# A decoder layer on one core: products of zeros in TensorE's idle places at the seams, and a finer wait of the down projection

**Profiler page.** How to read it: one execution, slowest core, us unless ns; L and a number is a source line. 1 busy time by engine, 2 the same in 40 slices (tenths; PEclk the granted TensorE clock), 3 DMA queues, 4 the chain that set the end, 5 groups by cost and what they waited for, 6 DMA issues and landing times. The chain is left out here.

```text
span 1442.9 us, 30108 instructions
## 1 busy us (share of the span) xinstructions
PE 1375.4 (95%) x9786; PEld 1082.1 (75%) x9786; DVE 1023.6 (71%) x2975; ACT 814.2 (56%) x2099; POOL 499.5 (35%) x802
## 2 busy tenths in 40 slices
PE   6899999999999998879999999999996999999998
PEld 5788888888888886479999999999984444444443
DVE  5566776667766664367777767776764899889995
ACT  3577677666777676343443344434431666666665
POOL 5677777777777775110000000010000111111110
PEclk9899999999999998989999999999998999999998
DMA  7667666666666768178756655566425311221111
GB/s 217 159 151 179 168 176 170 171 169 171 171 170 171 179 163 215 39 214 211 221 182 201 209 187 177 189 221 194 158 94 172 121 65 65 73 80 65 65 65 44
DMA packets 110380, 220.44 MB, mean 153 GB/s; under 512 B 12833, under 2 KB 44049, under 8 KB 110321
## 3 DMA queue, kind: packets, MB, share of 16 engines
q1 hardware_dynamic: 110320, 219.70, 53.5%
HBM read 132.61 MB, written 28.31 MB: 112 GB/s over the span
## 5 line engine op out<-in xcount | busy, mean ns | idle before, releaser
L372 ACT ACTIVATE sa_probs<-sa_scores,sa_neg_max 112x224 f32<-112x224 f32 x256 | 116.2, 454 | 63.8 <-DVE sa_neg_max L503 63.8
L503 DVE CUSTOM_DVE_ANT_0 sa_scores<-sa_scores,sa_mask 112x224 f32<-112x224 f32 (+1 forms) x512 | 151.5, 366 | 0.3
L288 POOL TENSOR_TENSOR sa_probs<-sa_probs,sa_rsums 112x896 f32<-112x896 f32 x64 | 107.5, 1680 | 98.7 <-DVE sa_rsums L509 98.7
L43 POOL TENSOR_TENSOR rs_tmp<-mean_var,newton 112x2 f32<-112x2 f32 x32 | 6.3, 196 | 388.7 <-DVE mean_var L1220 383.3
L1625 ACT ACTIVATE ff_gate<-ff_gate_psum,ff_scale_gate 128x512 f32<-128x512 f32 x112 | 74.3, 688 | 99.4 <-PE ff_gate_psum L1824 92.1
L513 DVE COPY sa_probs_t<-sa_turned 112x336 f32<-112x336 f32 x128 | 64.3, 502 | 89.0 <-PE sa_turned L690 89.0
L1824 PE MATMUL ff_gate_psum<-ff_gate_w,ff_y_t 128*128 128x512 bf16 x448 | 116.2, 382 | 5.3 <-DMA ff_up_w<-w_ternary 5.3
L1830 PE MATMUL ff_up_psum<-ff_up_w,ff_y_t 128*128 128x512 bf16 x448 | 115.9, 381 | 0.0
L43 POOL TENSOR_TENSOR tile_tmp<-tile_mean_var,tile_newton 128x1 f32<-128x1 f32 x28 | 5.3, 189 | 316.7 <-DVE tile_mean_var L1670 258.1
L1850 PE MATMUL ff_down_psum<-ff_down_w,ff_h_t 128*128 128x512 bf16 x448 | 104.0, 386 | 3.9 <-ACT ff_h_t L1635 1.7
L1346 PE MATMUL ca_bank<-ca_pt_hi,ca_ctx_hi 125*128 125x224 f32 x384 | 106.3, 277 | 1.5 <-DVE ca_pt_lo L1265 1.5
(11 more groups left out here) (181 smaller groups left out, 4237.0 us busy)
## 6 DMA issues: line engine op xcount, KB each, us to landing
sa_stacked<-sa_parts SPq DMA_DIRECT2D x512, 112.0 KB, 2.2
ca_ctx_t_raw<-in_context_t SPq DMA_DIRECT2D x32, 750.0 KB, 7.8
ca_ctx_raw<-in_context SPq DMA_DIRECT2D x32, 750.0 KB
sa_w_raw<-in_w_pieces SPq DMA_DIRECT2D x16, 768.0 KB, 5.2
ca_w_piece<-in_w_pieces SPq DMA_DIRECT2D x16, 768.0 KB, 5.0
x_in<-in_x SPq DMA_DIRECT2D x16, 448.0 KB, 4.0
sa_x_res<-in_x SPq DMA_DIRECT2D x16, 448.0 KB, 4.7
x<-sa_x_out SPq DMA_DIRECT2D x16, 448.0 KB, 5.7
```

The source lines that it names most:

```text
L288: nc.gpsimd.tensor_tensor(probs[gp][:, :, 0:2 * T], probs[gp][:, :, 0:2 * T], late, ALU.mult)
L372: nc.scalar.activation(probs[gp][:, h, 0:2 * T], scores[0:T, h, 0:2 * T], ACT.Exp, scale=-1.0, bias=neg_max[gp][:, G + h:G + h + 1], accum ...
L503: last = nc.vector.tensor_tensor_reduce(block, block, rows, -1.0, -MASKED, ALU.add, ALU.min, neg_max[gp][:, n:n + 1])
```

**Old kernel.**

| what | number |
|---|---|
| time, median of 3 runs | 1444.72 us (1444.43 to 1445.41) |
| the profiled execution, its own time | 1444.74 us |
| its span, first to last instruction | 1442.9 us |
| TensorE (PE) busy | 1375.4 us, 95% |
| VectorE (DVE) busy | 1023.6 us, 71% |
| ScalarE (ACT) busy | 814.2 us, 56% |
| GpSimd (POOL) busy | 499.5 us, 35% |
| mean granted TensorE clock | 0.977 of full speed |

**Reference program.**

```python
# x: (16, 224, 512) f32, context: (16, 750, 512) f32
x = x + attn(layernorm(x), w_qkv, w_out)       # causal, rope, 16 heads of 32
x = x + xattn(layernorm(x), context, Wq, Wk, Wv)  # one head of 512, softmax over 750 keys, no output projection
x = x + ffn(layernorm(x), w_gate, w_up, w_down)
# ffn: act_quant rounds each token's row to 127 steps of its largest magnitude,
#      weight_quant rounds a weight to -1, 0 or 1 times its mean magnitude
# ffn(x) = act_quant(silu(act_quant(x) @ Wg.T) * (act_quant(x) @ Wu.T)) @ Wd.T, inner size 2048
```

**Patch.** A tile `warm` of bf16 zeros is made once, and a helper `keep_busy(count, bank)` issues `count` products of it (128x128 by 128x256) into a PSUM bank that is free there; nothing reads them. The helper is called in twelve places, 338 products in all. In the down projection each half of the products waits for its own half of `h_t`, and TensorE turns the next tile's `y` between the two halves of `h` in place of after both. Three more waits are new: for the zeros ahead of the first call, for `v` in the last body of self attention, and for a gate in the last body of the feed forward part.

```diff
@@ self_attention
+            nc.vector.memset(warm[:], 0.0).then_inc(warm_ready, 1)
...
+            def keep_busy(count, bank):
+
+                for _ in range(count):
+                    mm(bank, warm[:, 0:128], warm[:], start=True, stop=True)
+
+            pe.wait_ge(warm_ready, 1)
+            keep_busy(48, scores[:, 0, 0:256])
             pe.wait_ge(const_in, 32)
...
+                if static and b == 0:
+                    keep_busy(10, scores[:, 0, 0:256])
                 if here:
                     half_scores(b, 0, 0)
...
+                if last:
+                    pe.wait_ge(v_ready, 2 * b + 2)
+                    keep_busy(40, work[0][:, 0:256])
                 if before:
                     turn_probs(4 * b - 1, 1, 2)
...
+                if static and b == 0:
+                    keep_busy(23, turned[1][:, 0:256])
                 if here:
                     turn_probs(4 * b, 0, 0)
...
+                if static and b == -1:
+                    keep_busy(14, scores[:, 0, 0:256])
                 if ahead:
                     pe.wait_ge(qk_read, 4 * b + 8)
                     project_v(b + 1, 0, 0)
@@ cross_attention
+                if static and b <= 0:
+                    keep_busy((36, 15)[b + 1], bank[0][:, 0:256])
                 if here:
                     scores(b)
...
+                if static and b == 0:
+                    keep_busy(52, bank[4][:, 0:256])
                 if here:
                     turn_probs(b, ahead)
@@ feed_forward
+            keep_busy(45, down_psum[:, 0:256])
             pe.wait_ge(consts_ready, 2)
...
-                pe.wait_ge(h_t_ready, 2 * i + 2)
                 for k in range(FC):
+                    if k % 8 == 0:
+                        pe.wait_ge(h_t_ready, 2 * i + k // 8 + 1)
                     last = mm(down_psum[:], h_t[:, k, :], down_w[:, k, :], start=(k == 0), stop=(k == FC - 1))
...
+                if parity is None and i == 0:
+                    keep_busy(32, down_psum[:, 0:256])
                 if here:
                     gate_up(i, p, 0)
                     gate_up(i, p, 1)
                     gate_up(i, p, 2)
+                if before and not here:
+                    pe.wait_ge(gate_ready, 4 * NT - 1)
+                    keep_busy(12, gate_psum[0][:, 0:256])
                 if before:
                     turn_h(i - 1, 0)
+                if ahead:
+                    turn_y(i + 1)
+                if before:
                     turn_h(i - 1, 1)
-                if ahead:
-                    turn_y(i + 1)
+                if before and not here:
+                    keep_busy(11, gate_psum[0][:, 0:256])
                 if here:
                     gate_up(i, p, 3)
```

More of the change, by code:

```diff
@@ L58, in self_attention @@
 def self_attention(nc, x, w_qkv, w_out, rope_cos, rope_sin, causal, ident, w_pieces, w_q, w_k, w_total, folded,
-                   norm, x1):
+                   norm, warm, x1):
     with ExitStack() as ctx:
@@ L115, in self_attention @@
         fold_banks = (work[0], work[1], work[1], work[0])
+        warm_ready = sem("warm_ready")
         const_in = sem("const_in")
@@ L869, in cross_attention @@
 def cross_attention(nc, x1, context, context_t, folded, norm, w_v_t, w_pieces, w_total, w_mean, w_ternary,
-                    tile_norm, x2):
+                    tile_norm, warm, x2):
     with ExitStack() as ctx:
@@ L1439, with feed_forward @@
 QMAX = 127.0
-def feed_forward(nc, x2, w_ternary, w_mean, identity, tile_norm, out):
+def feed_forward(nc, x2, w_ternary, w_mean, identity, tile_norm, warm, out):
     with ExitStack() as ctx:
@@ L1858, in body @@
                     gate_up(i, p, 2)
+                if before and not here:
+                    pe.wait_ge(gate_ready, 4 * NT - 1)
+                    keep_busy(12, gate_psum[0][:, 0:256])
                 if before:
                     turn_h(i - 1, 0)
-                    turn_h(i - 1, 1)
                 if ahead:
                     turn_y(i + 1)
+                if before:
+                    turn_h(i - 1, 1)
+                if before and not here:
+                    keep_busy(11, gate_psum[0][:, 0:256])
                 if here:
@@ L1885, in decoder_layer @@
         identity = sb("identity", [128, 128])
+        warm = ctx.enter_context(nc.sbuf_tensor("warm", [128, 256], BF16))
         norm = (identity, [sb(f"x_in{n}", [T, 2, D]) for n in range(2)], sb("y", [T, 2, D]), sb("bn", [T, 2, 6]),
@@ L1891, in decoder_layer @@
         self_attention(nc, x, w_qkv, w_out, rope_cos, rope_sin, causal, ident, w_pieces, w_q, w_k, w_total, folded,
-                       norm, x1)
+                       norm, warm, x1)
         tile_norm = ([sb(f"tile_x{n}", [128, D]) for n in range(2)], sb("tile_y", [128, D]), sb("tile_bn", [128, 6]),
@@ L1898, in decoder_layer @@
         cross_attention(nc, x1, context, context_t, folded, norm, w_v_t, w_pieces, w_total, w_mean, w_ternary,
-                        tile_norm, x2)
-        feed_forward(nc, x2, w_ternary, w_mean, identity, tile_norm, out.rearrange("b s d -> (b s) d"))
+                        tile_norm, warm, x2)
+        feed_forward(nc, x2, w_ternary, w_mean, identity, tile_norm, warm, out.rearrange("b s d -> (b s) d"))
 def kernel(**inputs):
```

**Forecast.** TensorE, busy 95% of the span, was taken to bound the kernel. Gains for the clock and 0.6 us for the finer wait sum to 17.8 us, less 4 us: 1431 us, 8 times in 10 between 1426 and 1438 us.

**Effect.** Run time stayed within half a per cent, down by 0.38%.

The changed kernel takes 1439.60 us (median of 5, 1437.13 to 1442.05), the kernel before 1444.72 us (median of 5, 1443.02 to 1446.73). The ratio is 0.9962, 95% interval 0.9949 to 0.9974: faster by 5 us, where 14 were forecast. The profiled execution of the changed kernel took 1440.01 us.

What follows compares the result with a forecast made beforehand.

Steps and rivals of the forecast that it cites:

- TensorE has next to no idle time there: Turn of `y` between the halves of `h`, feed forward part: claimed to give nothing, as TensorE hardly idles there.
- the finer wait was counted only at the end (0.6 us): Last down projection: half of the products start one copy earlier, 0.6 us gained.
- the zeros occupy waits, so that what follows runs at the full clock: At the seams between stages: zeros fill TensorE's waits, so later work runs at 2.4 in place of 1.2 GHz.
- 17.2 us for the clock: Whole kernel: the clock gains at start, 50 to 60 us, both attention seams, feed forward start and end.
- 4 us taken off: Whole kernel: 4 us deducted for products that outlast their wait and gains that the next wait swallows.
- start, to the last row of products of the first projection: Start of the kernel: the first projection gains about 2 us from the full clock.
- 50 to 60 us: Stretch early in self attention: about 4.4 us from the clock; slow stretches near 30 and 40 us give nothing.
- end of self attention: Work after TensorE's wait of 5.11 us there: 2.5 us gained from the full clock.
- cross attention: Start of cross attention, around the wait of 6.24 us: 4.5 us gained from the full clock.
- first tile of feed forward: Start of the feed forward part: only 1 us gained, because its weight loads end late.
- end, in kernels with the finer wait and the new order: End of the kernel: 2.8 us gained for the clock, counted apart from the finer wait's 0.6 us.
- The slower case of the forecast: Most of the 338 products, 38 us at full clock, keep back ready work: about 1454 us; chance of slower 0.03.

**Why the kernel got faster by 5 us and not by 14.**

**The main cause of the 5 us is the finer wait of the down projection.** Put alone on the kernel before, it takes 1441.12 us against 1445.54 us (ratio 0.9966, 0.9953 to 0.9979). The change with all 338 products of zeros left out takes 1440.07 us against 1445.07 us (0.9964, 0.9951 to 0.9978). The full change has 0.9962 (0.9949 to 0.9974). These are three ratios within 0.0004, two of them without a single product of zeros; each has an interval of about 0.0013 (1.9 us) either way.

**How it works.** `h` is the activation between the up and the down projection of the feed forward part, and TensorE turns (transposes) it first. ScalarE copies the turned `h` of a tile in two halves of about 0.96 us. Before, TensorE began the 16 down products when both were done, and stood still for 0.24 us in each tile. With a wait for each half it begins at once. The new order of the turns, alone worth nothing (0.9989, 0.9977 to 1.0002), adds 0.1 us once the finer wait is there: the first steady tiles go from 11.35 us to 10.99 us with both. At the very end the same wait cuts the pause ahead of the last down projection from 1.51 us to between 0.3 and 0.4 us, and its 16 products then took 3.61 us or 5.30 us in two traces without zeros, in place of 6.45 us at the lower clock.

**A term put too low: "TensorE has next to no idle time there", so that the finer wait was counted only at the end (0.6 us).** The prediction said this of the turn of the next tile's `y` between the two halves of `h`. The new order alone did give nothing, as forecast, but the reason was wrong: there was a gap of 0.24 us in each tile, and the finer wait, not the order, closed it. In the steady tiles of the kernel before, the idle column of the matmul rows is almost empty; the distance from start to start shows the gap, and so do the rows of the weight loads. The two rows of the down projection's groups in 1152 to 1410 us, matmuls and weight loads, of the kernel before (busy, mean ns, idle before and its cause):

```profile
L1850 PE MATMUL ff_down_psum<-ff_down_w,ff_h_t 128*128 128x512 bf16 x368 | 83.1, 379 | 1.9
```

```profile
L1850 PEld LDWEIGHTS ff_down_psum<-ff_down_w,ff_h_t 128*128 128x128 bf16 x368 | 34.3, 97 | 50.7 <-issue 12.6
```

and the weight loads of the changed kernel:

```profile
L1885 PEld LDWEIGHTS ff_down_psum<-ff_down_w,ff_h_t 128*128 128x128 bf16 x368 | 36.0, 98 | 43.4
```

A weight load is much shorter than a matmul (97 against 379 ns), so idle time between weight loads is no gap by itself. What the change took away is: 50.7 less 43.4 us, 7.3 us over 23 tiles, and the 12.6 us that the profile could put down to no wait ("issue") are named no longer. With the finer wait alone the row has 43.4 us too. The Trainium skill, "Perfetto Trace Analysis", section "Identifying the Most-Contended Engine", says that the busy share of matmuls is no good measure of how close a kernel is to its roofline, because matmuls are pipelined, and points to the arithmetic rate and the busy share of the weight loads. It speaks of busy and not of idle time; this trace agrees in that the matmul row, with 1.9 us idle, misses what the weight loads show. The term was sized at 0.6 us at the end alone; with the finer wait alone it measured 3.0 us in 26 tiles and 2.6 us at the end in the trace, 4.4 us in all by the medians.

**Why the steady tiles gave 4.4 us and not more.** From 11.35 to 10.99 us in each of 26 tiles would be 9.4 us. After three tiles the period swings between 11.0 and 11.5 us, and a new wait appears. VectorE's longest waits in 1150 to 1410 us, in the kernel before and in the changed one (total us, times, longest):

```profile
DVE ff_h_q L1733 <- ACT ff_h_round L1616: 10.1, 23, 0.4
DVE ff_h L1708 <- PE ff_up_psum L1830: 8.1, 23, 0.5
```

```profile
DVE tile_bn L1694 <- DMA tile_x<-x: 15.1, 23, 0.9
DVE tile_y L1702 <- POOL tile_rstd L1617: 6.9, 23, 0.3
```

The next tile's load, for which no wait shows in the kernel before, is now 0.66 us late in each tile (15.1 by 23), and holds up the layer norm and what hangs on it; with the finer wait alone VectorE waits 15.3 us for it. That the load is what caps the tile was read from these rows and not tried.

**The step that cost the forecast its 9 us: "the zeros occupy waits, so that what follows runs at the full clock", with 17.2 us for the clock and 4 us taken off.** Of the 13 us that were left for the zeros, next to nothing came: with all of them the ratio is 0.9962, with none of them 0.9964. The clock did rise, by the mean grant from 0.977 to 0.988. The time did not follow. The parts, read in single executions of the kernel before, of the changed kernel and of the six experiments (us; "without" are traces of kernels that have no zeros in that part, "with" of kernels that have them all there):

| part | forecast gain | without zeros | with zeros |
|---|---|---|---|
| start, to the last row of products of the first projection | 2 | 24.51, 26.11, 26.49, 26.52, 26.89, 26.92 | 26.33, 26.68 |
| 50 to 60 us: from one block of scores to the turn of the next group's probabilities | 4.4 | 14.68, 15.01, 15.34, 15.36 | 13.39, 14.48, 14.52, 14.57 |
| end of self attention: from the turn of probabilities ahead of the wait to the next product with raw weights (`w_raw`) | 2.5 | 19.82, 20.22, 20.29, 20.34 | 18.29, 18.29, 19.44, 20.09 |
| cross attention | 4.5 | 482.20, 482.24, 482.28, 482.41 | 481.03, 481.07, 481.78 |
| first tile of feed forward | 1 | 25.44, 25.46, 25.59, 25.60, 26.06, 26.40 | 26.74, 28.38 |
| end, in kernels with the finer wait and the new order | 2.8 | 26.86 | 27.48, 27.49, 27.55, 27.63 |

About 0.9 us came of 4.4 at 50 us, 1.1 of 2.5 at the end of self attention and 1.0 of 4.5 in cross attention; the first tile and the end lost. That gains and losses cancel is read from these traces. They show three reasons.
- *The work after a wait hands the gain to the next wait.* At 50 us the transposes ran in 0.79 us in place of 1.37, and then waited 0.97 and 1.13 us for ScalarE's copies, and the products behind these waits ran at the lower clock again (eight in 0.98 us, where eight took 0.97 us before and take 0.58 us at the full clock).
- *The zeros that open a stage outlast its wait.* The 36 ahead of cross attention kept a ready turn of `y` back by 5.53 us. The 45 ahead of the feed forward part put its first turn of `y` 19.10 us behind the start of the last output projection, in place of 13.94 us; with the 32 that follow they made the first tile longer by 1.3 to 2.9 us than the 25.46 us that it took without these 77. The deduction of 4 us for products that outlast their wait and for gains that the next wait swallows was the right kind of term and too small.
- *At the start the zeros did not keep the clock up.* They raised it, and it fell in the pauses behind them: with the 48 zeros the first projection ran slow until 20.8 us, without them until 21.1 us.

At the end, where 3.4 us were forecast for clock and finer wait together, 3.0 us came; without any zeros it was 3.8 us, so there the finer wait, with the new order, did the zeros' work. The slower case of the forecast, 1454 us if most of the products kept back work that was ready, did not come; its 38 us for the products follow from 3.61 us for 16, but for the 1454 us no working is given.

The trace that the forecast was read from was also a quick one at the start. Up to the third turn of `y` in self attention the four traces of kernels without any zeros there take 74.1 (the kernel before), 74.4, 78.2 and 78.2 us, the four with zeros 76.1 to 76.4 us. On the average there is no gain, but the spread is gone in these four. Why was not tried.

**What stays open.** The changed kernel without its 48 zeros at the start took 1437.10 us (0.9915 to 0.9952), without the 77 of the feed forward part 1438.16 us (0.9917 to 0.9959), without all four openings 1438.11 us (0.9926 to 0.9966). These medians are 1.4 to 2.5 us below the change's, but their intervals overlap its own, and those of the last two overlap that of the kernel without any zeros (0.9951 to 0.9978). The first only touches it: of the 12 executions without any zeros 11 lie above all six of the kernel that lacks the 48 alone (1433.29 to 1438.12 us). So the other 290 products may well win up to 3 us. That the opening zeros cost is shown in the first feed forward tile, by its parts; what the 48 at the start cost is not settled.

**What to carry to other kernels.**

Where an engine is busy throughout, look for idle time by the distance from start to start, and in the rows of the weight loads, and count a small gap by the tiles that repeat it: closing 0.24 us in a loop body gave 3.0 us over 26 tiles. Filling idle time to hold the clock gave little here, because the next wait took the gain back and because some of the filler was longer than its wait. A fixed number of products cannot follow a wait that varies; at the end of this kernel shortening the pause gave 3.8 us and filling it as well 3.0 us. When a tile gets faster, look which load or engine was just early enough before.

**What the runs showed of the hardware that was not expected.**

The first slow stretch of TensorE is no constant of the kernel: four products of 224 columns step at 0.86 us at the lower clock and 0.45 us at the full one, and the change of step came at about 15.5 us in one execution and between 19 and 21.6 us in seven others, with and without zeros ahead of it. In one of the seven, with the 48 zeros ahead, the first eight products still ran at the full clock (0.70 and 0.71 us for four, where slow ones take 1.05 to 1.20 us) before it fell. The Trainium skill, "TensorE: Matmul & The Clock Gate", Part 1, says that the number of slow matmuls at a kernel's start varies from run to run; these traces agree, over a range of 6 us.

The granted clock in the windows did not show that stretch everywhere: it reads 1.00 from 12 to 24 us in the kernel before, while the first rows there step at 0.86 us (in the changed kernel the same window reads 0.63). There the step is the better witness. The clock rises while zeros run, as it does for other products: the 45 at the entry of the feed forward part, behind a pause of 5.53 us, took 7.94 us, the 32 right after them 3.66 us, 176 and 114 ns each.
